# A four-chain decoder on eight cores: score maxima over two PSUM banks in one instruction, layer norm's epsilon on GpSimd, and new engine orders

## The edit

The score maxima are taken over both banks of a chain by one instruction with 128x1024 inputs instead of two with 128x512, and the biased scores of block 1 likewise; they wait for the second bank's scores. In block 1 the biased scores of a round are followed at once by their maxima. Layer norm's epsilon is added on GpSimd, ahead of the negation of the mean, instead of on VectorE. All five ORDER strings are new; the steps of TensorE, ScalarE, GpSimd and SyncE are the same in number, and those of VectorE are fewer by the merged ones.

```diff
--- before.py
+++ after.py
@@ -101,13 +101,12 @@
-        b_ve b_qr b_mx0 b_mx1 b_mx2 b_mx3 b_mx4 b_mx5 b_mx6 b_mx7 b_rc b_rm b_o b_y f_st0 f_st1 f_mv0 f_mv1 f_ve f_l
+        b_qr b_mx0 b_mx1 b_mx2 b_mx3 b_rc b_rm b_o b_y f_st0 f_st1 f_mv0 f_mv1 f_l
-        f_y 1_st0 1_st1 1_mv0 1_mv1 1_ve 1_qr 1_kr 1_bi0 1_bi1 1_mx0 1_bi2 1_mx1 1_bi3 1_mx2 1_mx3 1_bi4 1_bi5 1_mx4
-        1_bi6 1_mx5 1_bi7 1_mx6 1_mx7 1_rc 1_o 1_y x_st0 x_st1 x_mv0 x_mv1 x_ve x_qr x_kr x_mx0 x_mx1 x_mx2 x_mx3 x_mx4 x_mx5 x_mx6
-        x_mx7 x_rc x_o x_y g_st0 g_st1 g_mv0 g_mv1 g_ve g_am g_cl g_rc g_bk g_sc g_q2 g_hp0 g_hp1 g_t00 g_t01 g_t20         g_si0 g_hp2 g_t02 g_t03 g_t22 g_si1 g_hp3 g_t04 g_t05 g_t24 g_ax1 g_si2 g_t06 g_t07 g_t26 g_ax2         g_si3 g_ax3 g_ax g_ah g_clh g_rch g_bkh g_sch g_mu0 g_mu1 g_r20 g_r21 y0 y1""".split(),
+        f_y 1_st0 1_st1 1_mv0 1_mv1 1_qr 1_kr 1_bi0 1_mx0 1_bi1 1_mx1 1_bi2 1_mx2 1_bi3 1_mx3 1_rc 1_o 1_y x_st0 x_st1 x_mv0 x_mv1 x_qr x_kr x_mx0 x_mx1 x_mx2 x_mx3
...
@@ -136,30 +135,29 @@
 
 ORDER = {
     "pool": (
-        "01101p1030133031131212220010101231333010010032123323020233232212220312011003130321302212131012030133"
-        "020121231321121003030320320323222"
+        "130p111300033103222200100133310120003101110313033222121233223202122301112030133032103221201130101233"
+        "003321122012200131300033223132222"
     ),
     "vector": (
-        "pp1ppw0ppppppp111p3p00p1101ww00w10w1w010ww1w1131ww3w031100113323101030301022233330232320013231013121"
-        "3132211223200200220020022333313323311022122122021201113100033100002311030022331331322030211331111212"
-        "212000300320002211111111333230303033002000111223323222223313313000111221222322211003311w033020022001"
-        "3001132123133311133221122122111012211101013101011130031103203001330320230033203023003020223032332230"
-        "2323223220223202323302202023322"
+        "pwp1p0pppp3pppp1p11pp0001ww11w3w3300w30ww0w330ww3w1312000031100331100031300112211023313132223w102030"
+        "2032222121221221223332031001122232010331000010113110301011323333112203033112112300320022232333212211"
+        "1000033332211102222110033310102122312300003323132211122011001120232011201003300111301300033020030022"
+        "3331103303213233120220022213122232132213223201231203323223120032211"
     ),
     "scalar": (
-        "ppppp101p1p0ppp110pp0w10033311013030w322323112121321200002021w33313131101100212023012023031013130132"
-        "3112032102032012023203030231312013031211223010002332021332131331020202011213221023103311010211210132"
-        "320303w0320001233w1231013231123113220121022120112031010130313120311310131231202302021012023003233003"
-        "3300230322030203322233223022222203322"
+        "ppp0p1p1ppppp01p110w33p1003033010w333013w122222020000w112111w203332330001001010121212132210313303303"
+        "1302113012202303103121023122301312311110302002120332033312331220101203302313211021222023100311013111"
+        "2302320103200300133312312132101210010320103302203122211103212330301123001020201230212302330200320033"
+        "0113312333221232232122222300222113322"
     ),
     "tensor": (
-        "01ppppp1ppppp1p1010p01p0w31033w1ww0101w330110w1101w1032100302302123233332330321201312122122301212102"
-        "1010012030103213031301303031013021320232121123203203210321020203231032020313103121202303213012323312"
-        "0102132101021302013012012313010131323012310120210230321312032130301232103213131021213201210130210120"
-        "20321130113031023032032123023030232323120120320012120233332303222220023320203322"
+        "01pppppppppp3p10111p00p1w30333w0ww3w010w1330w0033321001120030113231103312201231220000032220221201022"
+        "1011020131013121310313010313313230320321322013132202003131132200210121323312011231003232102133302130"
+        "1221300132012231303023101321032101231010302310211023231032320101230131213311202102010102312030130213"
+        "03102303102322012013103132113232032020032202223023233232230222202211332020331221"
     ),
     "sync": (
-        "21111110000001331333300w32222223w22111111000000333333222222111111010000031333330202222233221032"
+        "2ww00000011111103333033112322222322111111000000333333222222111111000000133133330033222222220321"
     ),
 }
 
@@ -762,22 +760,20 @@
     for b in range(B):
         e.wait_ge(*dve(f"{tag}_st{b}"))
         e.bn_aggr(t["sv"][:, b, :], t["stat"][:, b, :]).then_inc(*done(f"{tag}_mv{b}"))
-    e.wait_ge(*dve(f"{tag}_mv1"))
-    e.tensor_scalar(t["rv"][:], t["sv"][:, :, 1], LN_EPS, None, ALU.add).then_inc(*done(f"{tag}_ve"))
-    yield
-
-
-def maximum(e, c, tag, u, s):
-
-    m = c.t["m"][:].rearrange("p b (r o) j -> p r b j o", o=2)[:, row_group(u), u // GROUPS]
-    e.tensor_reduce(m, s.rearrange("p (j o) t -> p j o t", o=2), AX.X, ALU.max, negate=True).then_inc(*c.dve.now(f"{tag}_mx{u}"))
+    yield
+
+
+def maximum(e, c, tag, v, s):
+
+    m = c.t["m"][:, v // 2].rearrange("p (i x o) j -> p x i j o", i=2, x=2)[:, v % 2]
+    e.tensor_reduce(m, s.rearrange("p (i j o t) -> p i j o t", i=2, j=KT, o=2), AX.X, ALU.max, negate=True).then_inc(*c.dve.now(f"{tag}_mx{v}"))
 
 
 def maxima_vector(e, c, tag):
 
-    for u in range(B * GROUPS):
-        e.wait_ge(*c.pe.at(f"{tag}_s{u}"))
-        maximum(e, c, tag, u, bank(c, u % 2))
+    for v in range(2 * B):
+        e.wait_ge(*c.pe.at(f"{tag}_s{2 * v + 1}"))
+        maximum(e, c, tag, v, flat(c.ps))
         yield
 
 
@@ -786,31 +782,17 @@
     t, pe, dve, done = c.t, c.pe.at, c.dve.at, c.dve.now
     k["need"](e, k["pos_at"]("fire_b3"))
 
-    def biased(u):
-        e.wait_ge(*pe(f"{tag}_s{u}"))
-        e.scalar_tensor_tensor(out=flat(t["s"][:, u % 4]), in0=c.ps[:, u % 2, :], scalar=SCALE, in1=flat(k["pos_bias"][:, row_group(u)]),
-                               op0=ALU.mult, op1=ALU.add).then_inc(*done(f"{tag}_bi{u}"))
-
-    def reduced(u):
-        e.wait_ge(*dve(f"{tag}_bi{u}"))
-        maximum(e, c, tag, u, t["s"][:, u % 4])
-
-    for b in range(B):
-        first = GROUPS * b
-        if b:
-            e.wait_ge(*pe(f"{tag}_u{b - 1}"))
-        biased(first)
-        yield
-        biased(first + 1)
-        yield
-        for u in (first + 2, first + 3):
-            reduced(u - 2)
-            yield
-            biased(u)
-            yield
-        reduced(first + 2)
-        yield
-        reduced(first + 3)
+    by_half = k["pos_bias"][:].rearrange("p (i x) j o t -> p x i (j o t)", i=2)
+    for v in range(2 * B):
+        x = v % 2
+        s = t["s"][:, 2 * x:2 * x + 2].rearrange("p i a t -> p i (a t)")
+        if v == 2:
+            e.wait_ge(*pe(f"{tag}_u0"))
+        e.wait_ge(*pe(f"{tag}_s{2 * v + 1}"))
+        e.scalar_tensor_tensor(out=s, in0=c.ps, scalar=SCALE, in1=by_half[:, x], op0=ALU.mult, op1=ALU.add).then_inc(*done(f"{tag}_bi{v}"))
+        yield
+        e.wait_ge(*dve(f"{tag}_bi{v}"))
+        maximum(e, c, tag, v, flat(t["s"][:, 2 * x:2 * x + 2]))
         yield
 
 
@@ -1419,14 +1401,14 @@
         e.wait_ge(*act(f"{tag}_v"))
     for v in range(2 * B):
         if v:
-            e.wait_ge(*dve(f"{tag}_mx{2 * v - 1}"))
+            e.wait_ge(*dve(f"{tag}_mx{v - 1}"))
         if v == 2 * B - 1:
             e.wait_ge(*act(f"{tag}_mT0"))
         for i, mm in scores(e, c, v, ROWS + masked):
             mm.then_inc(*done(f"{tag}_s{2 * v + i}"))
         yield
         if v == 2 * B - 2:
-            e.wait_ge(*dve(f"{tag}_mx{2 * v}"))
+            e.wait_ge(*dve(f"{tag}_mx{v}"))
             maxima_tensor(e, c, tag, k, 0)
             yield
     maxima_tensor(e, c, tag, k, 1)
@@ -1468,7 +1450,7 @@
         for x in range(2):
             v = 2 * b + x
             if x:
-                e.wait_ge(*dve(f"{tag}_bi{2 * v - 1}"))
+                e.wait_ge(*dve(f"{tag}_bi{v - 1}"))
             for i, mm in scores(e, c, v):
                 mm.then_inc(*done(f"{tag}_s{2 * v + i}"))
             yield
@@ -1733,9 +1715,10 @@
 
     t, dve, pool, done = c.t, c.dve.at, c.pool.at, c.pool.now
     e.wait_ge(*dve(f"{tag}_mv1"))
-    e.tensor_scalar(t["ng"][:], t["sv"][:, :, 0], -1.0, None, ALU.mult).then_inc(*done(f"{tag}_ng"))
+    e.tensor_scalar(t["rv"][:], t["sv"][:, :, 1], LN_EPS, None, ALU.add).then_inc(*done(f"{tag}_ve"))
+    e.tensor_scalar(t["ng"][:], t["sv"][:, :, 0], -1.0, None, ALU.mult)
     k["need"](e, k["pos_at"]("neg_half"))
-    e.wait_ge(*dve(f"{tag}_ve"))
+    e.wait_ge(*pool(f"{tag}_ve"))
     e.tensor_tensor(t["rs"][:], t["rv"][:], k["neg_half"][:], ALU.pow).then_inc(*done(f"{tag}_rs"))
     e.wait_ge(*pool(f"{tag}_rs"))
     e.tensor_tensor(t["nm"][:], t["ng"][:], t["rs"][:], ALU.mult).then_inc(*done(f"{tag}_nm"))
@@ -1761,7 +1744,7 @@
 
     t, dve, pool, done = c.t, c.dve.at, c.pool.at, c.pool.now
     m, m3, part = t["m"][:, b].rearrange("p h j -> p (h j)"), t["m3"][:, b], f"_{b}"
-    e.wait_ge(*dve(f"{tag}_mx{GROUPS * b + GROUPS - 1}"))
+    e.wait_ge(*dve(f"{tag}_mx{2 * b + 1}"))
     e.tensor_copy(m3[:, 0], m).then_inc(*done(f"{tag}_m1{part}"))
     e.wait_ge(*pool(f"{tag}_m1{part}"))
```

(13 more changed lines are left out.)

## What the kernel has to compute

```python
def _layernorm(x, axis=-1, eps=1e-05):
    m = jnp.mean(x, axis=axis, keepdims=True)
    v = jnp.var(x, axis=axis, keepdims=True)
    return (x - m) / jnp.sqrt(v + eps)
...
x = x + _L0_attn_ref(_layernorm(x, axis=-1), ...)           # window of 7 keys, tag "a"
x = x + _L0_xattn_ref(_layernorm(x, axis=-1), ctx_1024, ctx_1024, mask_BxS2_fk1, ...)  # "b": masked 128x128 softmax
x = x + _L0_ffn_ref(_layernorm(x, axis=-1), ...)            # "f": routed slots with a GRU
x = x + _L1_attn_ref(_layernorm(x, axis=-1), ...)           # "1": causal softmax with a bias per head
x = x + _L1_xattn_ref(_layernorm(x, axis=-1), ctx_1024, ...)  # "x": 128x128 softmax
x = x + _L1_ffn_ref(_layernorm(x, axis=-1), ...)            # "g": ternary weights, convolution, silu

# in "b", "1" and "x", for each of the 16 heads:
att = jnp.einsum('bhqd,bhkd->bhqk', q, k) * scale + bias      # a bias in "1" alone
att = jax.nn.softmax(att, axis=-1)
y = jnp.einsum('bhqk,bhkd->bhqd', att, v)
```

## Where the time went without the edit

| | us |
|---|---|
| median of 3 runs | 452.38 |
| the runs | 451.85 to 456.36 |
| span of the profiled execution, slowest core (core 5) | 451.9 |
| spans of the eight cores in it | 445.8 to 451.9 |
| TensorE matmul busy | 349.4 (77%) |
| VectorE busy | 346.7 (77%) |
| ScalarE busy | 253.9 (56%) |
| GpSimd busy | 170.9 (38%) |

### Its profile

One profiled execution on the slowest core, in us unless ns is written; L12 is line 12 of the kernel. 1 busy time (PEld: TensorE's weight loads), 2 busy tenths in 40 slices (PEclk: granted clock), 3 DMA queues, 4 the chain that ended last, 5 costly groups with the idle time before them and its releaser, 6 DMA issues.

```text
span 451.9 us, 8619 instructions; the slowest of 8 cores (445.8 to 451.9 us)
## 1 busy us (share of the span) xinstructions
PE 349.4 (77%) x3270; PEld 269.6 (60%) x3270; DVE 346.7 (77%) x784; ACT 253.9 (56%) x433; POOL 170.9 (38%) x293
## 2 busy tenths in 40 slices
PE   0889878476758887998899899999979787754126
PEld 0767646254446666676678688887867666532114
DVE  1257989969998756758698884869457796999997
ACT  2453413134227575666656555565844977989653
POOL 2664401785988572100332313314223241243320
PEclk9999989578855999999999999999998898985558
DMA  7994000102243426000163313222432300000002
GB/s 197 265 252 132 1 1 0 49 1 73 71 121 95 146 78 210 4 2 1 43 180 97 101 36 107 71 73 71 131 89 57 90 3 3 1 24 1 1 0 71
DMA packets 34530, 33.35 MB, mean 74 GB/s; under 512 B 6920, under 2 KB 32488, under 8 KB 34488
## 3 DMA queue, kind: packets, MB, share of 16 engines
q1 hardware_dynamic: 33816, 31.73, 25.1%
q10 hardware_dynamic: 672, 1.07, 0.9%
HBM read 12.40 MB, written 1.05 MB: 30 GB/s over the span
## 4 chain that ended last, share of the span: by engine, by line
DVE 37%; PE 32%; ACT 9%; POOL 9%; issue 7%; DMA 3%; SPq 2%; DVEq 0%; POOLq 0%; ACTq 0%
PE banks L1363 4%; DVE chain_m L773 4%; PE banks L1526 3%; PE banks L1400 3%; DVE chain_arena L866 3%; ACT chain_xn L1133 3%; DMA chain_mask_c<-in_mask_cols 3%; PE banks L1392 2%; PE banks L1484 2%; DVE chain_stat L761 2%; POOL chain_rs L1739 2%; DVE chain_arena L1071 2%; PE banks L1354 2%; PE banks L1380 2%; ACT chain_arena L1182 2%
## 5 line engine op out<-in xcount | busy, mean ns | idle before, releaser
L773 DVE TENSOR_REDUCE chain_m<-banks 128x4 f32<-128x512 f32 x64 | 41.8, 684 | 19.6 <-PE banks L1392 19.5
L1133 ACT ACTIVATE chain_xn<-chain_xa,chain_nm,chain_rs 128x256 f32<-128x256 f32 x48 | 27.8, 635 | 31.4 <-POOL chain_nm L1741 31.3
L1756 POOL TENSOR_TENSOR chain_arena<-chain_arena 128x512 bf16<-128x512 f32 x24 | 29.3, 1226 | 33.9 <-ACT chain_arena L1166 33.9
L1392 PE MATMUL banks<-chain_arena 96*128 96x128 bf16 (+1 forms) x384 | 31.5, 231 | 9.5 <-issue 7.3
L1182 ACT ACTIVATE chain_arena<-banks 128x1024 f32<-128x1024 f32 x32 | 32.5, 1022 | 6.5 <-PE banks L1447 6.4
L1392 PEld LDWEIGHTS banks<-chain_arena 96*128 96x128 bf16 (+1 forms) x384 | 25.5, 104 | 15.2 <-issue 10.9
L1810 POOL TENSOR_TENSOR chain_arena<-chain_arena 128x512 f32<-128x512 f32 x16 | 22.3, 1403 | 27.3 <-DVE chain_arena L910 27.2
L1736 POOL TENSOR_SCALAR chain_ng<-chain_sv 128x2 f32<-128x2 f32 x24 | 6.3, 264 | 65.8 <-DVE chain_sv L764 65.7
L1765 POOL CAST chain_m<-chain_m 128x16 bf16<-128x16 f32 x24 | 6.4, 268 | 64.2 <-DVE chain_m L773 64.1
L1400 PE MATMUL banks<-chain_arena,chain_va 128*32 128x128 f32 x768 | 27.8, 290 | 2.0 <-ACT chain_arena L1182 1.8
L1841 POOL TENSOR_TENSOR chain_arena<-chain_arena 128x256 f32<-128x256 f32 x16 | 16.5, 1031 | 33.0 <-DVE chain_arena L1071 33.0
(11 more groups left out here) (307 smaller groups left out, 1027.0 us busy)
## 6 DMA issues: line engine op xcount, KB each, us to landing
chain_arena<-chain_arena SPq DMA_DIRECT2D x144, 128.0 KB, 2.4
chain_xn<-in_ctx SPq DMA_DIRECT2D x4, 256.0 KB, 7.2
chain_xa<-in_x SPq DMA_DIRECT2D x4, 256.0 KB, 7.9
late<-in_w1t SPq DMA_DIRECT2D x1, 1024.0 KB, 14.8
f_w2t<-in_w2t SPq DMA_DIRECT2D x1, 1024.0 KB, 17.6
out<-chain_xa SPq DMA_DIRECT2D x4, 256.0 KB, 2.2
wqkv0T<-in_wqkv0T ACTq DMA_DIRECT2D x1, 768.0 KB, 7.1
wihT<-in_whh SPq DMA_DIRECT2D x1, 768.0 KB, 7.9
```

Of the source, the lines that this page charges most:

```text
L773: e.tensor_reduce(m, s.rearrange("p (j o) t -> p j o t", o=2), AX.X, ALU.max, negate=True).then_inc(*c.dve.now(f"{tag}_mx{u}"))
L1133: e.activation(out, source, ACT.Identity, scale=t["rs"][:, b:b + 1], bias=t["nm"][:, b:b + 1]).then_inc(*done(f"{tag}_xn{b}"))
L1392: mm = e.matmul(c.ps[:, i, c0:c0 + T], t["Sq"][0:rows, h, j, b, :], t["Sk"][0:rows, h, j, b, :], start=True, stop=True)
L1756: e.tensor_tensor(flat(t["P" + name][:, 2]), flat(t["r" + name]), flat(t["P" + name][:, 1]), ALU.subtract).then_inc(*c.pool.now(f"{tag}_{n ...
```

## Forecast, written ahead of the run

TensorE was taken to bound most rounds, VectorE 50 to 100 us and the end. Of some 12 us VectorE saving a third, 4 us, was counted, nothing sure for the new orders: 448.5 us, range 440 to 457.

## On the chip

Run time went up by 1.1%.

The changed kernel took 1.0114 times the time of the kernel before, 95% interval 1.0086 to 1.0142. The medians over 20 runs each were 461.65 and 453.71 us; they include disturbed runs, which the ratio leaves out. That is slower by just over 1%, where 448.5 us and "faster" had been forecast.

The account below looks back on a forecast made before the run.

Parts of the forecast that it names:

- What bounds the kernel: TensorE nearly full from 200 to 350 us (47.69 of 50 from 250 to 300), VectorE from 50 to 100 and at the end.
- What VectorE saves: Maxima and biased scores about 7 us less, epsilon 5.1 us: together some 12 us, 3.5% of VectorE's busy time.
- the merging term: Maxima and biased scores, 83.8 us in 128 instructions, were to take about 77 us when merged, 7 less.
- The latency of the norm: In each norm, GpSimd instructions of about 264 ns replace 212 ns of VectorE; latency stays within 0.1 us a norm.
- Within 0.1 us a norm: Claimed limit on the change in each layer norm's latency when epsilon moves from VectorE to GpSimd.
- A third of the saving reaches the end, 4 us: Of VectorE's 12 us saved, a third, 4 us, was counted as shortening the kernel; where TensorE is full most is absorbed.
- the later start of the maxima: A merged maximum waits past the first bank, delaying a round's first half by some 0.6 us, which other chains can fill.
- Nothing sure for the new orders: The five new ORDER strings were counted as no sure gain or loss, their effect able to have either sign.
- The way to the other side: TensorE idles in full stretches: 0.5 us in a third of 48 rounds costs 8 us, about 457; slower by over 1%: 0.20.

## Afterwards

### Why the prediction was wrong

| ratio to the kernel before | old orders | new orders |
|---|---|---|
| old operations | 1 | 1.0068 (1.0034 to 1.0103) |
| epsilon on GpSimd | 1.0206 (1.0155 to 1.0256) | 1.0120 (1.0082 to 1.0158) |
| merged instructions | 1.0177 (1.0138 to 1.0216) | 1.0153 (1.0099 to 1.0207) |
| both | 1.0328 (1.0277 to 1.0380) | 1.0114 (1.0086 to 1.0142) |

The main cause of the measured outcome: neither operation shortens the kernel in any order that was tried, and the new orders, which take away nearly all that the operations cost in the old ones (3.3%), cost 0.7% by themselves (1.0068 with the old instructions). With the operations in them it is 1.1%. This much the runs show.

Where in the kernel the new orders lose it is read from the traces and was not tested. From the start of the last layer norm's statistics to the end of the program, each of the four kernels with the new orders takes 55.4 to 56.3 us on every core, and each of the seven with the old orders 49.4 to 50.8 us, whatever their operations. With the new orders VectorE has 49.8 instead of 45.4 us of work behind that point and idles 5.6 instead of 4.0 us, because none of the four chains is finished when the last one begins its last block, where one used to be (its result was added at 388 us; now the first is added at 446 us). In the median over the cores the changed kernel reaches that point at 395.5 us, against 397.7 us in the kernel before, and 416.8 us with all operations in the old orders. So 2.2 us earlier there and 6.1 us longer behind it is the loss: 3.9 us of a typical core.

This sum does not say that the end is what has to be put right. Part of the longer end is work that was moved there, and the stretch ahead is not shorter by what left it: VectorE has 291.9 us of work ahead of that point instead of 300.7, TensorE 323.5 instead of 331.8, and the point comes only 2.2 us earlier. There the chain of work that ended last has gone over to TensorE: its share of the span is 47 to 57% in the cores of the four kernels with the new orders, against 31 to 33% in the kernel before. Whether the time would return if only the end of the orders were changed was not tried.

Point by point:

- **What bounds the kernel.** It was said that TensorE is nearly full from 200 to 350 us, VectorE from 50 to 100 us and at the end. The traces agree. But a full engine was taken to mean that only its work counts. With engines that take their steps in a fixed order, the time that one step holds up the next counts as well.
- **What VectorE saves.** About 7 us were forecast for merging and 5.1 for the epsilon, 12 in all. The merged groups fell from 83.8 to 78.1 us, 5.7. But a group's own time leaves out that its instructions overlap their neighbours: with merging alone, in the old orders, VectorE's busy time as a whole fell by only 2.4 us, with both operations by 7.7 us, and in the changed kernel by 4.5 us (346.2 to 341.7, median over the cores), since the new orders put 2.4 to 3.2 us back. So the merging term was nearly three times too large. That alone does not make a kernel slower. The Trainium skill, "Vector Engine (DVE) Microarchitecture Reference", section 5.2 (Measured stream behaviour on trn2), has a cost of about 75 ns for each instruction after overlap. By that page the 64 instructions that merging removes would save an estimated 4.8 us. The trace is near it for the groups alone, 5.7 us or 89 ns each; for VectorE as a whole it was 2.1 to 3.0 us, 33 to 47 ns each, in the four pairs of kernels that differ in the merging alone, and the measurement decides.
- **The latency of the norm.** "Within 0.1 us a norm" was the first step that failed. VectorE's 0.17 us addition ran beside GpSimd's negation, so it was free; on GpSimd the two run in turn, and the path went from 1.17 to 1.50 us. With the epsilon moved alone, in the old orders, the kernel took 2.1% longer, and ScalarE's wait for the norm rose from 31.3 to 39.4 us. In the changed kernel that wait is 10.7 us, against 8.1 us with the new orders and the old instructions: the new orders hide most of it. Whether the rest costs time there is not settled (1.0068 with the epsilon on VectorE, 1.0120 with it on GpSimd, overlapping intervals).
- **A third of the saving reaches the end, 4 us.** None did. Merging alone in the old orders made the kernel 1.8% slower. The cause is a held bank: in one round in four of blocks b and x TensorE wants the first bank as soon as its maxima are taken, and a merged instruction keeps that bank for 1.22 us, where one for this bank alone reads it in 0.68 us. With the merged maxima of these rounds split again into two instructions, the ratio fell from 1.0177 to 1.0021, and with merging in block 1 only it was 1.0013. The forecast named the later start of the maxima, left it to the other chains, and did not see the longer hold.
- **"Nothing sure for the new orders".** Entered as zero, they cost 0.7% with the old instructions, some 3 us, and give back 2.1 points where the operations are in (1.0328 to 1.0114). No single term can be added for them, but zero was wrong: in the changed kernel this is the largest part of the loss that a run shows.
- **The way to the other side.** It was priced at about 457 us, and 1.0114 of the kernel before's 452.4 us is 457.5 us, just outside the range of 440 to 457. That the time came out right is luck, for the mechanism did not: the new orders and a wait for both banks were to leave TensorE idle in its full stretches. From 200 to 350 us TensorE is busy for 142.2 us in the changed kernel and 141.5 us in the kernel before (medians over the cores). With two per-bank instructions made to wait for both banks in the old orders the kernel took only 1.0056, so the other chains did fill most of that wait, as had been forecast.

One rival stays open. In the new orders the cores' mean granted TensorE clock is lower, 0.875 to 0.882 in most cores of the changed kernel's profile against 0.889 to 0.897 before. Two of the windows, core 0 of each kernel, are these; the first is of the kernel before, the second of the changed one (behind the length TensorE's busy us come first; the last three columns are granted clock, DMA share, GB/s).

```profile
375.00:400.00 25.00, 20.14 (x186) 16.25 (x184) 20.71 (x51) 21.44 (x39) 4.63 (x10) 0.86 0.03 11
```

```profile
375.00:400.00 25.00, 15.37 (x137) 11.84 (x137) 21.23 (x48) 21.97 (x39) 7.66 (x12) 0.73 0.00 1
```

TensorE is less busy there, 15.4 instead of 20.1 us, and spends more of the time at 1.2 GHz. Whether the clock adds to the loss or only follows from the emptier stretches was not separated. Behind the last norm's statistics the clock is not lower (0.61 before, 0.66 in the changed kernel, on core 0), so it does not explain the longer end. Ahead of them it is, 0.93 and 0.91, and that is where TensorE now has the larger share of the chain that ended last.

### What to carry to other kernels

An instruction that runs on a full engine beside another engine's work may add nothing to the path through both; moved in line with that work it becomes latency, and in the old orders here 0.33 us in 24 places cost 2.1%. Before merging two instructions, look for whoever waits for the first half: in the old orders it was worth 1.6% to leave 8 of 48 places unmerged. Take what a merge frees from the busy time of the whole engine, not from its own group: 2.4 us here and not 5.7. When the order of steps is retuned, compare the time from the last chain's last stage to the end as well as the time up to it, with the work in each: here all four chains finished together, and the end was 6 us longer while the stretch ahead of it hardly gained.

### What the runs showed of the hardware

Independent 512-column VectorE instructions in a row overlap at their ends, so that merging two of them saves little. Four biased scores in a row, each 0.68 us long, took 2.48 us in the timeline of the kernel before, while one of 1024 columns takes 1.22 us:

```profile
280.18 2.48 DVE L791 SCALAR_TENSOR_TENSOR chain_arena<-banks,pos_bias 128x512 f32<-128x512 f32 x4
```

So the four start 0.60 us apart.

A VectorE copy can be held up by a GpSimd instruction. The four 32x16 copies into fire_w take 0.15 to 0.17 us each in the kernel before. In the changed kernel their mean on core 0 is 995 ns, and that is one copy of 3.49 us beside three short ones. A GpSimd instruction of 3.6 us had started just ahead of it:

```profile
L327 DVE COPY fire_w<-narrow 32x16 f32<-32x16 f32 x4 | 4.0, 995 | 0.0
```

```profile
L327 DVE COPY fire_w<-narrow x4: 155/168/3487, 9.2 to 13.0; 32x16 f32<-32x16 f32 x4
```

```profile
9.16 4.02 DVE L327 COPY fire_w<-narrow 32x16 f32<-32x16 f32 x4
9.36 3.61 POOL L408 TENSOR_TENSOR pos_bias<-causal,fb 128x2048 f32<-128x2048 f32 x1 [4.61 <-DMA causal<-in_causal]
```

This happened in three of the eight cores of the changed kernel, and in each of them the copy ended 0.03 us after the GpSimd instruction. In the other five the last copy had started before the GpSimd instruction and took 0.17 us. In the kernel before, that GpSimd instruction starts 7 us or more behind the copies.

Two small GpSimd instructions can start closer together than each is recorded to take. Layer norm's negation is recorded at 0.23 us, and the power behind it starts 0.20 us later in the kernel before and 0.19 us later in the changed one. Behind the addition of epsilon, recorded at 0.23 us too, the negation starts only 0.31 us later. The addition raises a semaphore, but so does the negation in the kernel before, so that does not tell them apart; what does was not looked into.
